# Attention: TensorE takes two steps at a time

**Profiler page.** One profiled execution on the slowest core, in us unless ns is written; L12 is line 12 of the kernel. 1 busy time (PEld: TensorE's weight loads), 2 busy tenths in 40 slices (PEclk: granted clock), 3 DMA queues, 4 the chain that ended last, 5 costly groups with the idle time before them and its releaser, 6 DMA issues. The chain is left out here.

```text
span 4382.9 us, 41638 instructions
## 1 busy us (share of the span) xinstructions
PE 3546.8 (81%) x13744; PEld 1928.2 (44%) x13744; DVE 2188.6 (50%) x3598; ACT 1381.3 (32%) x1713; POOL 1617.7 (37%) x1613
## 2 busy tenths in 40 slices
PE   6996699999698899769999968787995496547457
PEld 5775433333476533323333336663333243223335
DVE  3232656565344555455555536566563344545443
ACT  1010145555211155314444431112552132113223
POOL 1111000000000000048778856755303477777770
PEclk9998799999798899869999979897997798778766
DMA  4444512221333222243333134344322622212220
GB/s 153 134 125 144 130 30 43 43 43 19 103 126 132 64 58 53 98 102 72 79 82 80 50 103 168 124 147 94 72 51 97 162 56 81 74 54 57 66 61 12
DMA packets 356973, 377.11 MB, mean 86 GB/s; under 512 B 220096, under 2 KB 225312, under 8 KB 356592
## 3 DMA queue, kind: packets, MB, share of 16 engines
q1 hardware_dynamic: 285136, 222.35, 18.9%
q0 software_dynamic: 57888, 147.05, 11.6%
q10 hardware_dynamic: 13824, 6.17, 0.6%
HBM read 274.47 MB, written 100.96 MB: 86 GB/s over the span
## 5 line engine op out<-in xcount | busy, mean ns | idle before, releaser
L932 DVE TENSOR_REDUCE cross_mx<-cross_ps_a 128x1 f32<-128x512 f32 x1024 | 659.9, 686 | 425.7 <-PE cross_ps_a L828 423.1
L505 POOL DMA_INDIRECT out_rows<-table,out_idx x640 | 643.9, 1006 | 204.9 <-issue 194.7
L904 ACT ACTIVATE cross_p<-cross_ps_b 128x1024 f32<-128x1024 f32 x512 | 523.9, 1023 | 538.7 <-PE cross_ps_b L851 535.6
L838 PE MATMUL cross_ps_o<-cross_p,cross_v 128*33 128x512 f32 x2048 | 550.6, 616 | 0.3
L1380 POOL IOTA pos_pos_i<- 128x320 int32 x4 | 3.4, 862 | 1323.1 <-POOLq L86 1323.1
L828 PE MATMUL cross_ps_a<-cross_kst,cross_qst 96*128 96x512 f32 x1024 | 374.3, 443 | 88.2 <-DVE cross_oT L967 55.9
L932 DVE TENSOR_REDUCE self_mx<-self_ps_a 128x1 f32<-128x512 f32 x512 | 329.8, 686 | 220.5 <-PE self_ps_a L828 220.2
L851 PE MATMUL cross_ps_b<-cross_qst,cross_kst 97*128 97x512 f32 x1024 | 377.9, 451 | 4.8 <-PE cross_ps_o L838 4.8
L505 POOL DMA_INDIRECT cross_rows<-table,cross_idx x320 | 302.6, 946 | 110.5 <-issue 94.8
L171 PE MATMUL moe_m<-moe_wh,moe_xh 128*128 128x512 f32 x640 | 266.6, 417 | 87.4 <-DVE moe_lo L1279 30.9
L904 ACT ACTIVATE self_p<-self_ps_b 128x1024 f32<-128x1024 f32 x256 | 261.9, 1023 | 235.5 <-PE self_ps_b L851 232.3
(11 more groups left out here) (338 smaller groups left out, 5264.9 us busy)
## 6 DMA issues: line engine op xcount, KB each, us to landing
moe_raw<-in_L_ffn_W_experts SPq DMA_DIRECT2D x32, 1024.0 KB, 5.4
table<-ctx_kv POOLq DMA_DIRECT2D x32, 512.0 KB, 8.6
cross_kst<-k_hi SPq DMA_DIRECT2D x64, 256.0 KB, 5.2
moe_raw<-in_L_ffn_W_qkv SPq DMA_DIRECT2D x12, 1024.0 KB, 7.1
out_rows<-table,out_idx POOLq DMA_INDIRECT x640
v<-ctx_vo POOLq DMA_DIRECT2D x8, 1056.0 KB, 8.9
cross_v<-v SPq DMA_DIRECT2D x32, 264.0 KB, 6.3
ctx_x<-in_ctxT SPq DMA_DIRECT2D x8, 1024.0 KB, 5.3
```

Source lines behind the costliest of these rows:

```text
L505: pool.indirect_dma_start(self.rows[u][:, s, :], None, self.table.rearrange("(n a) -> n a", a=1), bass.IndirectOffsetOnAxis(self.idx[u][:, ...
L838: mm = pe.matmul(ps_o[u % 2][64 * i:64 * i + V1, :], v[u][:, s, :], p[s % PR][:, i * HALF:(i + 1) * HALF], start=(s == 0), stop=(s == NK - ...
L904: act.activation(p[s % PR][:, :], ps_b[s % 2][:, :], ACT.Exp, scale=SCALE).then_inc(exp_done[s % 2], 1)
L932: dve.tensor_reduce(mx[:, a, i:i + 1], ps_a[i][:, :], X, ALU.max).then_inc(a_free[i], 1)
```

**Timings so far.**

- time, median of 3 runs: 4383.45 us (4382.71 to 4384.49)
- profiled execution, its time: 4384.57 us
- its span: 4382.9 us
- PE busy: 3546.8 us (81%)
- DVE busy: 2188.6 us (50%)
- ACT busy: 1381.3 us (32%)
- POOL busy: 1617.7 us (37%)
- granted TensorE clock, mean: 0.884

**Reference program.**

```python
# cross: Q from x (1024 rows), K and V from ctx_1024 (2048 rows)
scores = jnp.einsum('bhqd,bhkd->bhqk', Q, K) / scale
weights = jax.nn.softmax(scores, axis=-1)
attn = jnp.einsum('bhqk,bhkd->bhqd', weights, V)
# self: q, k, v all from x (1024 rows)
attn = jnp.einsum('bqhd,bkhd->bhqk', q, k) / jnp.sqrt(jnp.asarray(hd, x.dtype))
attn = jax.nn.softmax(attn, axis=-1)
attn_out = jnp.einsum('bhqk,bkhd->bqhd', attn, v).reshape(B, S, D)
```

**Modification.** TensorE's `step` now does nothing for an odd step; an even step does two. Its order is: the unit of step s, the transposed scores of s and s+1, the unit of step s+1, the values of s-2 and s-1, then any further unit. EARLY goes from 3 to 4, so each unit stands one step earlier. ScalarE copies the finished head out after the exponential of step 1 and no longer of step 0. The number of matmuls, reductions and exponentials stays as it was.

```diff
--- before.py
+++ after.py
@@ -689,7 +689,7 @@
     NH = len(batches) * H
     PR = 4
     R = 4
-    EARLY = 3
+    EARLY = 4
 
     S_SCORES, S_WEIGHTS, S_OUT = (R + 1, R + 3, R + 5) if NK > 2 * R else (R + 1, R + 2, R + 3)
     assert NA == NK
@@ -697,7 +697,8 @@
 
     units = [[(1, s + EARLY)] if s + EARLY <= NA else [(2, s + EARLY - NA - 1)] for s in range(NK)]
     units[NK - 1].append((2, EARLY - 1))
-    assert units[NK - 2] == [(2, 0)] and units[NK - 1] == [(2, 1), (2, 2)]
+    assert units[NK - 2] == [(2, 1)] and units[NK - 1] == [(2, 2), (2, 3)]
+    assert NK % 2 == 0 and R % 2 == 0 and PR == 4
     with ExitStack() as ctx:
         t = Tools(nc, ctx, tag)
         kst = [t.sb(f"kst{i}", [P, TK], F32R) for i in range(HU)]
@@ -839,31 +840,43 @@
                                    start=(s == 0), stop=(s == NK - 1), skip_group_check=True)
                 mm.then_inc(p_used[s % PR], 1)
 
+            def scores(j, u, s):
+                n = j * HU + u
+                if s >= 2 or not isinstance(n, int) or n > 0:
+                    pe.wait_ge(exp_done[s % 2], n * (NK // 2) + s // 2)
+                for i in range(2):
+                    mm = pe.matmul(ps_b[s % 2][:, i * 512:(i + 1) * 512], kst[u][0:97, s * P:(s + 1) * P],
+                                   qst[u][0:97, i * 512:(i + 1) * 512], start=True, stop=True)
+                mm.then_inc(b_full[s % 2], 1)
+
             def step(j, u, s, left):
+
+
+                if s % 2 == 1:
+                    return
                 n = j * HU + u
-                if s == 0:
-                    for i in range(2):
-                        pe.wait_ge(a_free[i], n * (NA + 1) + (NA + 1))
+                old = isinstance(n, int) and n == 0
+                now = lambda k, part: [unit(j, u + ahead, a) for ahead, a in units[k][part] if left is None or ahead <= left]
                 if s < NK:
-                    if s >= 2 or not isinstance(n, int) or n > 0:
-                        pe.wait_ge(exp_done[s % 2], n * (NK // 2) + s // 2)
-                    for i in range(2):
-                        mm = pe.matmul(ps_b[s % 2][:, i * 512:(i + 1) * 512], kst[u][0:97, s * P:(s + 1) * P],
-                                       qst[u][0:97, i * 512:(i + 1) * 512], start=True, stop=True)
-                    mm.then_inc(b_full[s % 2], 1)
-                    for ahead, a in units[s][:1]:
-                        if left is None or ahead <= left:
-                            unit(j, u + ahead, a)
+                    now(s, slice(0, 1))
+                    if s == 0:
+                        for i in range(2):
+                            pe.wait_ge(a_free[i], n * (NA + 1) + (NA + 1))
+                    scores(j, u, s)
+                    scores(j, u, s + 1)
+                    now(s + 1, slice(0, 1))
                 if s > 0:
+                    with_v(j, u, s - 2)
                     with_v(j, u, s - 1)
-                elif not isinstance(n, int) or n > 0:
-                    with_v(*((j, u - 1) if u > 0 else (j - 1, HU - 1)), NK - 1)
+                elif not old:
+                    pj, pu = (j, u - 1) if u > 0 else (j - 1, HU - 1)
+                    with_v(pj, pu, NK - 2)
+                    with_v(pj, pu, NK - 1)
                 if s < NK:
-                    for ahead, a in units[s][1:]:
-                        if left is None or ahead <= left:
-                            unit(j, u + ahead, a)
-
-                if s == 0 and not (isinstance(n, int) and n == 0) or s == NK:
+                    now(s, slice(1, None))
+                    now(s + 1, slice(1, None))
+
+                if s == 0 and not old or s == NK:
                     pj, pu = (j, u) if s == NK else (j, u - 1) if u > 0 else (j - 1, HU - 1)
                     pe.wait_ge(p_used[(NK - 1) % PR], (pj * HU + pu) * (NK // PR) + NK // PR)
                     pe.sem_inc(o_full[pu % 2], 1)
@@ -904,7 +917,7 @@
                 act.activation(p[s % PR][:, :], ps_b[s % 2][:, :], ACT.Exp, scale=SCALE).then_inc(exp_done[s % 2], 1)
                 if (1, NA) in units[s] and (left is None or left >= 1):
                     max_row(j, u + 1)
-                if s == 0 and not (isinstance(n, int) and n == 0):
+                if s == 1 and not (isinstance(n, int) and n == 0):
                     copy_out(*((j, u - 1) if u > 0 else (j - 1, HU - 1)))
 
             def copy_out(j, u):
```

**Predicted.** The prediction took TensorE to bound the attention stages; 32 cross heads losing 0.7 us and 32 self heads losing 1.1 us made 58 us, shaded to 42, giving 4425 us, range 4350 to 4465.

**After the run.** Run time went up by 3.6%.

The changed kernel takes 4543.62 us (median of 4 runs, 4540.1 to 4548.6) against 4383.97 us for the kernel before (4 runs on the same chip): 160 us more, a ratio of 1.0361 with a 95% interval of 1.0348 to 1.0374. The profiled execution took 4540.1 us, its span is 4538.5 us, its mean granted clock 0.878 (0.884 before).

A forecast was written before the change was run, and what follows sets the result against it.

The forecast's parts named there:

- the wait for the row of maxima: Once per head, the unit behind the row waits for ScalarE's exponential and two casts: a TensorE stall of 1.7 us.
- the price of a head: Loss summed over each head's pairs: 0.7 us per cross head, 1.1 us per self head.
- An ordinary pair gains 0.1 us: Ordinary pairs of steps: about 0.1 us gain each, 0.6 us per cross head, 0.2 per self head.
- fewer turns between kinds of matmul: TensorE loses about 0.11 us at each turn, so a pair should shrink from 4.2 to about 3.9 us.
- a bank that is not yet reduced: A pair's second unit waits for VectorE to reduce both banks, which stalls the pair by about 0.2 us.
- The pair with the row of maxima is 1.3 us worse: Once per head, banks come free at 3.4 us instead of 1.5 to 1.7: 1.3 us worse.
- A head's end: Two units back to back, one waiting for four reductions: about 1.1 us against 0.7 now, with similar gains, so neutral.
- Self heads lose 1.1 us: Self attention: each of 32 self heads was to lose 1.1 us.
- All 32 cross heads: Cross attention: each of 32 cross heads was to lose 0.7 us.
- The strongest way to the other side: VectorE frees banks in time; 384 pairs keep 0.3 us each, row costs 0.8 per head: 4320 us; faster given 0.2.

**Why the prediction was right in sign and wrong in size.**

The forecast was 4425 us, 42 us slower, from 4350 to 4465; measured were 4543.62 us, 160 us slower. TensorE was named as the bound, and the wait for the row of maxima as the largest cost. That held. The sum came to 58 us and was shaded to 42, away from the result. The step that failed is the price of a head: 1.1 us for each of 32 self heads, 35 us, where they lost 127 us. In it the wait for the row was priced as idle time at the full clock alone, and a second wait, for the negated maxima, was left out. Of the cross heads, charged with 0.7 us each, the 16 of batch 0 lost 2 us each and the 16 of batch 1 nothing.

**The main cause.** With steps taken in pairs and EARLY at 4, the unit that follows the row of maxima is issued ahead of a pair's value matmuls, and it needs PSUM banks that ScalarE frees only after an exponential, one with each of two casts. TensorE idles 1.3 us there, once per head, with ready work standing behind it: 18.9 us in the cross heads of batch 0, 18.2 and 18.7 us in the self heads of the two batches, 56 us in all. In self attention the granted clock fell from the 2.4 to the 1.2 GHz level for 3 to 7 us in 22 of 30 heads, which costs 32 us more: with that idle time filled in the self heads by six useless matmuls the kernel took 4511.4 us against 4543.6, and the clock fell twice. With the other wait of a self head filled in its place, the one for the negated maxima, it still fell 22 times, and the kernel took 4545.3 us. The waits for the casts and the clock together make 88 us. The check from the other side agrees: paired steps with EARLY at 3 cost 40 us, EARLY at 4 without pairs costs 27, both together 160, so 92 us belong to their meeting. Putting that one unit back behind the values gave 67 us back (4474.3 us, 93 above the kernel before), less than 88, because it then stood next to another unit and waited 0.55 us for VectorE: these waits grew by 7.6 us in the cross heads of batch 0 (from 13.6 to 21.2) and by 7.8 and 7.7 in the self heads of the two batches (from 8.9 and 9.0 to 16.7).

**An ordinary pair gains 0.1 us: right.** It takes 4.15 us instead of 4.22. The forecast was 0.3 us saved by fewer turns between kinds of matmul, less 0.2 us for a bank that is not yet reduced. The four score matmuls in a row hold TensorE 0.93 us, where two pairs of them held it 1.14, and the eight value matmuls 1.84 instead of 1.96. The second unit of a pair comes 1.5 us behind the first and its second bank is not yet reduced: it is 0.81 us from this unit to the values instead of 0.55.

**The pair with the row of maxima is 1.3 us worse: nearly right.** In a cross head it went from 4.33 to 5.81 us, 1.48 worse. The idle time in it was 1.32 us and not the 1.7 forecast, since the unit starts as soon as the first of the two casts has freed its bank.

**A head's end was called neutral: wrong.** The forecast set two units back to back at the head's end against the same before. The pair with the extra unit takes 5.96 us. With the pair before it, it is 10.10 us, against 9.87 for the same four steps and unit before: 0.23 worse. The pair opened by the transposes of the finished head was not in the forecast: it takes 5.11 us in a cross head, 0.96 above an ordinary pair, where the same transposes cost 0.34 us before. VectorE must divide the head (0.63 us) before it reduces the pair's first unit, and the second unit, only 1.5 us behind, waits for it; with a step of 2.1 us between units there was room for that. Cross heads of batch 0 so lost 2.04 us each and not 0.7.

**Self heads lose 1.1 us: wrong, they lost 4.9 in the median.** Two terms were missing. EARLY at 4 puts the row of maxima of a self head into step 4, right behind the transposes and VectorE's division of the finished head, and TensorE then idles for the negated maxima (18.6 us in 15 heads, 2.0 before). Each part alone brings such a wait: 11.7 us with one step at a time and EARLY at 4, where self heads went from 18.69 to 19.40 us, and 18.5 us with pairs and EARLY at 3, where the row comes right behind the last unit. So it does not belong to the 92 us above. The other missing term is the clock: at the full level a self head of this order takes 21.8 us, and most took 23.1 to 24.6. Eight value matmuls behind the two waits took up to 3.6 us instead of 1.91.

**All 32 cross heads were charged: wrong.** The 16 of batch 1 lost nothing, 575.9 us from first to last after 576.9 before, and 573 to 577 us in all kernels run here. Yet TensorE waited for the casts there too, 18.9 us in 15 heads. This is that stretch before and after (the engines in the order PE, PEld, DVE, ACT, POOL, busy and count; then clock, DMA share, GB/s):

```profile
1948.57:2525.46 576.89, 550.52 (x2075) 214.60 (x2076) 332.06 (x580) 276.02 (x302) 463.26 (x468) 0.95 0.31 72
```

```profile
2048.57:2624.44 575.87, 532.03 (x2062) 228.94 (x2064) 331.85 (x579) 263.89 (x301) 464.39 (x468) 0.97 0.32 72
```

GpSimd is busy with the gathers for 463 us, and its waits for issue between them come to another 88 us, so 551 of 577 us are taken by its chain. TensorE's longer heads fit into waits it had there already: seven heads that carry sampling took 40.6 to 44.1 us before, and after the change one head alone took over 40 (41.1). Of its 577 us before, TensorE spent 48 at the lower clock, and 20 of 576 after. That this chain is the bound of the stage is read from the busy time and from a total that no order of TensorE's work moved; it was not tried by shortening the gathers.

**The strongest way to the other side,** 4320 us by VectorE freeing the banks in time, did not come: even in the kernel with paired steps and EARLY at 3 an ordinary pair took 4.15 us, so that it kept 0.07 us and not 0.3.

The Trainium skill, page "TensorE: Matmul & The Clock Gate", section "HAM oscillation — how this bites in real kernels", tells of a kernel whose TensorE falls to the lower clock in every round of a loop because a wait for DMA of about 3 to 5 us recurs in every round, and advises to restructure the loop so that TensorE stays busy. The waits here are shorter than those of that kernel, so the page does not give this case. The traces show the same pattern with waits of 1.2 and 1.3 us: the clock fell in 22 of 30 self heads, and in 2 where the wait for the casts was filled.

**What to carry to other kernels.**

When an in-order engine's work is regrouped, check every wait of one group against what stands behind it: a wait of 1.3 us cost nothing while values stood ahead of it, and everything when they stood behind. Do this for the rare places of a loop (hand-overs through a third engine, the end of a head) and not only for the ordinary step, since here the ordinary step gained and three places per head lost. Price an idle time of TensorE that recurs with the clock too, and leave out of the sum the stages in which another engine's chain is the longer one.

**What the runs showed of the hardware that was not expected.**

The clock fell after an idle time of TensorE of only 1.32 us, with no gap in the engine's busy time in the 6 us before it (the kernel in which matmuls fill the wait for the negated maxima). In the 30 self heads it fell 22 times in the changed kernel and 22 times in that one, twice with the wait for the casts filled, and never with both filled. In cross attention, where the same wait of 1.3 us comes every 37.6 us instead of every 23, it fell 8 times in 30 heads. The wait for the negated maxima was enough only where it was longer than usual: it is 1.5 to 1.7 us in five self heads and 1.1 to 1.3 in the others, and with the wait for the casts filled the clock fell in two of these five and in no other. In the changed kernel it fell in four of the five before the wait for the casts had begun, six more of its 22 falls came within the first 0.4 us of that wait, and twelve after its end. So the wait for the casts is enough for a fall, but in the changed kernel the two waits act together in part of the heads. Why the same wait brings a fall in one head and none in the next was not settled.

Adding work was free and more than free: 180 matmuls, put where TensorE idled, left the time as it was in one place (4545.3 us against 4543.6) and shortened the kernel by 32 us in the other.
